# Expert weights of both layers: loads issued by SyncE in the routing phase instead of at the end of the layer norm's phase

## The diff under test

The call that issues the expert weights is taken out of SyncE's program in the layer norm's phase, where it stood between the issue of the row stores and the wait for them, and becomes SyncE's whole program in the routing phase. This is done in both layers. The same DMAs are issued in the same order; the router's small load stays where it was.

```diff
-def layernorm_phase(..., rows_dram=None, loads=None, late_loads=None, x_loaded=None):
+def layernorm_phase(..., rows_dram=None, loads=None, x_loaded=None):
...
                     sp.dma_start(rows_dram[b * SEQ:(b + 1) * SEQ, :].rearrange("(t p) d -> p t d", p=P),
                                  xn[:, b % places, :, :]).then_inc(rows_stored, 16)
-            if late_loads:
-                late_loads(sp)
             if rows_dram is not None:
                 sp.wait_ge(rows_stored, 16 * BATCH)
...
-def route_phase(nc, mix, loads, up_high, up_split, xnT, ident, to, rows_dram):
+def route_phase(nc, mix, loads, ups, down, up_high, up_split, xnT, ident, to, rows_dram):
...
         block = ctx.enter_context(nc.Block())
 
+        @block.sync
+        def _(sp):
+            loads.start(sp, ups, down)
+
...
-                            loads=lambda sp: loads.start_router(sp, w_router), late_loads=lambda sp: loads.start(sp, (w_fc,), w_proj))
-            route_phase(nc, mix, loads, up[0], up_split, xnT, ident, to, rows_dram)
+                            loads=lambda sp: loads.start_router(sp, w_router))
+            route_phase(nc, mix, loads, (w_fc,), w_proj, up[0], up_split, xnT, ident, to, rows_dram)
...
-                                loads=lambda sp: loads.start_router(sp, gate_w), late_loads=lambda sp: loads.start(sp, (w1, w3), w2))
-                route_phase(nc, mix, loads, up[0], up_split, xnT, ident, to, rows_dram)
+                                loads=lambda sp: loads.start_router(sp, gate_w))
+                route_phase(nc, mix, loads, (w1, w3), w2, up[0], up_split, xnT, ident, to, rows_dram)
```

More of the change, by code:

```diff
@@ L134, with layernorm_phase @@
 LN_CHAIN = 2 * TILES + BATCH
-def layernorm_phase(nc, tag, signals, call, x_sb, ident, xnT, rows_dram=None, loads=None, late_loads=None, x_loaded=None):
+def layernorm_phase(nc, tag, signals, call, x_sb, ident, xnT, rows_dram=None, loads=None, x_loaded=None):
     with ExitStack() as ctx:
```

## The computation

```python
x = x + L0_attn(layernorm(x))
x = x + L0_ffn(layernorm(x))       # 8 experts, 256x256 up and 256x256 down, top 2 by router
x = x + L1_attn(layernorm(x))
x = x + L1_ffn(layernorm(x))       # 16 experts, w1 and w3 256x176, w2 176x256, top 2 by router

# L1_ffn
probs = softmax(x @ gate_w)
topk_w, topk_i = top_k(probs, 2); topk_w = topk_w / sum(topk_w)
for e in range(16):
    out = out + combine[:, e:e+1] * ((silu(x @ w1[e]) * (x @ w3[e])) @ w2[e])
```

## The kernel as it stood

| | |
|---|---|
| time, median of three | 1576.54 us |
| the profiled execution's own time | 1577.35 us |
| its span in the trace | 1575.6 us |
| PE, DVE, ACT, POOL busy | 80%, 66%, 56%, 36% of the span |
| layer norm's phase of layer 1's experts, its first instruction | 1325.12 us |
| routing phase of layer 1, its first instruction | 1360.72 us |
| experts' phase of layer 1, its first instruction | 1416.32 us |
| routing phase of layer 0, its first instruction | 777.32 us |
| granted TensorE clock, mean | 0.909 |

### One profiled run, no edit

How to read it: one execution, slowest core, us unless ns; L and a number is a source line. 1 busy time by engine, 2 the same in 40 slices (tenths; PEclk the granted TensorE clock), 3 DMA queues, 4 the chain that set the end, 5 groups by cost and what they waited for, 6 DMA issues and landing times. The chain is left out here.

```text
span 1575.6 us, 28728 instructions
## 1 busy us (share of the span) xinstructions
PE 1256.7 (80%) x8627; PEld 1105.0 (70%) x8659; DVE 1046.1 (66%) x2721; ACT 882.7 (56%) x2306; POOL 561.5 (36%) x814
## 2 busy tenths in 40 slices
PE   3799999999999999999519845678888886217993
PEld 2799989899999989898318744556667675116882
DVE  6576767677676767677474445478887886285444
ACT  5455656566565556555425525577887775325541
POOL 4122322323222313222036740265554441145772
PEclk8899999999999999999659985889999998558996
DMA  4000000000000000000502351765444401802335
GB/s 131 1 21 1 21 2 20 0 20 0 15 5 0 20 0 20 0 1 1 160 21 87 101 167 44 214 83 67 56 53 53 53 0 41 234 13 67 100 102 198
DMA packets 73275, 86.39 MB, mean 55 GB/s; under 512 B 6992, under 2 KB 65792, under 8 KB 73216
## 3 DMA queue, kind: packets, MB, share of 16 engines
q1 hardware_dynamic: 64000, 60.49, 16.7%
q0 software_dynamic: 9216, 25.18, 5.3%
HBM read 61.52 MB, written 24.12 MB: 54 GB/s over the span
## 5 line engine op out<-in xcount | busy, mean ns | idle before, releaser
L454 POOL TENSOR_TENSOR l0a_probs<-l0a_probs,a_inverse 128x128 f32<-128x128 f32 x64 | 25.7, 402 | 512.1 <-DVE a_inverse L761 512.1
L663 ACT ACTIVATE l0a_probs<-a_score,a_shift 128x128 f32<-128x128 f32 (+3 forms) x256 | 134.2, 526 | 69.9 <-DVE a_shift L756 63.9
L1723 ACT ACTIVATE a_probs<-a_score,a_shift 128x128 f32<-128x128 f32 (+3 forms) x256 | 134.7, 535 | 26.3 <-DVE a_shift L1795 25.2
L1812 DVE TENSOR_TENSOR a_pT_lo<-a_turn,a_pT_hi 128x384 fp32r<-128x384 f32 (+1 forms) x192 | 113.7, 594 | 47.6 <-ACT a_pT_hi L1734 47.6
L751 DVE CUSTOM_DVE_ANT_0 a_score<-a_score,l0c_causal_row 128x128 f32<-128x128 f32 (+3 forms) x256 | 123.3, 502 | 4.3 <-PE a_score L51 1.8
L769 DVE TENSOR_TENSOR a_pT_lo<-a_turn,a_pT_hi 128x384 fp32r<-128x384 f32 (+1 forms) x192 | 114.9, 599 | 13.4 <-ACT a_pT_hi L673 11.8
L673 ACT CAST a_pT_hi<-a_turn 128x384 fp32r<-128x384 f32 (+1 forms) x192 | 97.3, 511 | 42.2 <-PE a_turn L544 41.3
L1734 ACT CAST a_pT_hi<-a_turn 128x384 fp32r<-128x384 f32 (+1 forms) x192 | 93.4, 530 | 38.8 <-PE a_turn L1639 38.8
L1795 DVE TENSOR_REDUCE a_shift<-a_score 128x1 f32<-128x128 f32 (+3 forms) x256 | 111.6, 477 | 4.3 <-PE a_score L1631 4.3
L1605 POOL TENSOR_SCALAR a_probs<-a_probs,a_inverse 128x256 f32<-128x256 f32 (+2 forms) x192 | 110.2, 592 | 0.0
L456 POOL TENSOR_SCALAR l0a_probs<-l0a_probs,a_inverse 128x256 f32<-128x256 f32 (+2 forms) x192 | 109.9, 590 | 0.0
(11 more groups left out here) (369 smaller groups left out, 4577.3 us busy)
## 6 DMA issues: line engine op xcount, KB each, us to landing
l_qs<-qk_parts SPq DMA_DIRECT2D x56, 128.0 KB, 4.6
l_ks<-qk_parts SPq DMA_DIRECT2D x56, 128.0 KB, 8.1
qk_parts<-p_parts SPq DMA_DIRECT2D x16, 384.0 KB, 3.0
l1f_up_lo<-in_L_ffn_w_dram SPq DMA_DIRECT2D x4, 1408.0 KB, 11.8
token_rows<-ln_xn SPq DMA_DIRECT2D x8, 512.0 KB, 2.9
l0me_picked<-choice_outs SPq DMA_DIRECT2D x8, 512.0 KB, 7.4
l1f_up_lo<-choice_outs SPq DMA_DIRECT2D x8, 512.0 KB, 8.1
all_x<-in_L_attn_x_dram SPq DMA_DIRECT2D x4, 512.0 KB, 5.9
```

The lines of the kernel that those rows point to most:

```text
L663: last = act.activation(probs[u % 2][:, TRI[i]:TRI[i] + (i + 1) * P], score_bank[bank][:, col:col + (i + 1) * P], ACT.Exp, bias=shift[:, u ...
L1723: last = act.activation(probs[u % 4][:, TRI[i]:TRI[i] + (i + 1) * P], score_bank[bank][:, col:col + (i + 1) * P], ACT.Exp, bias=shift[:, u ...
L1812: dve.tensor_tensor(pT[v % 2][1][:, at:at + width], turn_bank[group][:, 0:width], f32(pT[v % 2][0][:, at:at + width]), ALU.subtract).then_ ...
```

## Forecast, written ahead of the run

Where the change acts, SyncE's issuing, not arithmetic, was taken to bound the kernel. Gains of 14 us (layer 1) and 2.3 us (layer 0) sum to 16.3; 1576.5 - 16.3 = 1560.2 us, predicted as 1560.3, range 1556.5 to 1564.5.

## On the chip

Change in run time: -1.0%.

The changed kernel takes 1559.83 us (median of four runs, 1559.70 to 1560.54) against 1576.03 us of the kernel before, measured on the same chip (1573.98 to 1577.63): a ratio of 0.9895 with a 95% interval from 0.9880 to 0.9911, so 16.2 us less. The profiled execution took 1559.74 us with a span of 1558.0 us, against 1577.35 us and 1575.6 us before.

A forecast was written before the change was run, and what follows sets the result against it.

The forecast's parts named there:

- The gaps: End of layer norm, VectorE done but SyncE still issuing weights: 16.1 us in layer 1, 2.3 in layer 0, both removed.
- What was given back: Layer 1's routing: up weights land later, GpSimd's later subtractions hold VectorE; gain about 14 us, not 16.1.
- Layer 0: Layer 0's routing: weights still land before they are needed, so the 2.3 us gain is kept.
- The way to a loss: Layer 1's routing: up weights some 20 us later than reckoned, GpSimd holds the gathers, near 1580 us; slower: chance 0.03.
- the sum of the terms: Whole kernel: 14 us from layer 1 plus 2.3 us from layer 0, 16.3 us less.

## Afterwards

### Why the prediction was right

The time fell from 1576.0 to 1559.8 us; 1560.3 had been predicted (the sum behind it gives 1560.2). The main cause is that SyncE's issuing of the expert weights no longer holds the end of the layer norm's phase: in layer 1 the gap between the layer norm's last operation and the routing's first fell from 16.57 us to 0.29, in layer 0 from 2.81 to 0.30.

- **The gaps.** The prediction read them as the time from VectorE's last operation to the end of SyncE's last issue, 16.1 us and 2.3 us. Measured were 16.28 and 2.51 us. (Some 0.5 us lie between SyncE's last issue and the routing's first operation in the kernel before, and 0.3 us of gap are left in the changed one.) That it is the issuing and not the landing: with the up weights still issued in the layer norm and only the down weights moved, layer 1's routing began 0.47 us behind the end of the last up issue, while the last up weights landed only 9.0 us after that, and the gap was 8.59 us. That it is not the traffic: with the weights moved and 48 DMAs of 64 bytes issued by SyncE in their place, the gap was 11.99 us (some 0.8 us of it the landing of the last one, for which SyncE waited) and the kernel 9.4 us slower than the changed one.
- **What was given back.** The prediction said that ScalarE would wait for the up weights from about 1357 to 1365.5 us, and that GpSimd's subtractions, then later, would hold VectorE further along its chain, at a net cost of 2.1 us. ScalarE waited 9.05 us; VectorE was held for 11.8 us where it had been held for 9.3; the routing became 2.11 us longer. The weights came as reckoned: 21.2 us after the layer norm's end, where the prediction's figures give 21.3. In this, two small errors nearly cancel: the last up issue came 0.6 us later than reckoned, and it landed after 12.5 us and not 13.3, which is the longest landing and not that of the last issue. With GpSimd's subtractions cut to one element the routing took 45.70 us in the kernel before and 45.93 in the changed one, although ScalarE still waited 8.29 us there: the hold is the cause, not the wait. That the size came out at just 2.1 us is in part luck. In two other kernels with the changed routing of layer 1 (layer 1 alone changed; 48 small DMAs added in the layer norm) it became 1.3 and 1.2 us longer: GpSimd began some 0.6 us sooner on VectorE's chain and held it for 2.0 us more than before, not 2.5, and the part up to the cast was 0.6 and 0.8 us shorter, not 0.4. Before, the subtractions' first 2.5 us ran beside VectorE's searches for the top two, which were not held; after, VectorE met them at once with an operation that was. The Trainium skill ("SBUF — State Buffer", Who interferes with whom) states that VectorE's operations with two inputs in SBUF contend with GpSimd instructions that read SBUF, that casts can do so in a two-port mode, and that whoever gets the shared ports first has them for the whole instruction. The trace agrees in what was held, though in which mode the cast ran it does not show: the held operations are a cast and two-input `tensor_tensor`s, and the last of them ended 0.3 us behind GpSimd's subtractions (1374.64 us against 1374.36).
- **Layer 0.** Its weights were said to land in time. They did: ScalarE's first cast of them came 15.7 us after the routing's start (15.9 before), and the routing took 43.91 us against 44.08.
- **The way to a loss**, weights landing some 20 us later than reckoned, did not come about: the longest landing was 13.6 us, 13.3 before.
- **What was not foreseen** are differences between executions outside the change: the profiled execution of the changed kernel was 3.6 us shorter between layer 0's experts and layer 1's second layer norm, and 2.6 us longer in layer 1's experts. The first is not shown to be of the change: over six other kernels the same stretch took from 519.4 to 523.4 us with no order in what they change. The second stretch took 158.5 to 159.8 us in all the others, two of which have the changed kernel's whole program of layer 1's routing and experts; its cause stays open. That the sum of the terms, 16.3 us, meets the median's 16.2 us so closely is in part luck, since the kernel before alone ranged from 1573.1 to 1581.4 us over its runs, and the two differences outside the change nearly cancel.

The change in layer 0 by itself is shown by the trace alone; its time, 1574.9 us against 1576.5, is not clear of the scatter.

### What to carry to other kernels

Where phases end with a barrier, read for each phase which engine leaves last; if it is the queue that issues loads for the next phase, move the issues behind the barrier, as far as the next phase's first users can wait, and count the issuing time (here 20.3 us for six DMAs of 8448 KB in all) rather than the landing time. Then follow the data that now comes later to the operations that use it, and ask whom they hold: a helper's split that had partly run beside operations that are not held may now meet ones that are. Moving only the part of the issues that nobody needs soon (the down weights) gave nothing back, but kept 8.6 us of the gap, and was the worse trade here: gap and routing of layer 1 together took 62.9 us, against 58.0 with all issues moved, and the kernel 1563.6 us against 1559.8.

### What the runs showed of the hardware

- How long SyncE takes to issue a DMA depends on what is queued before it. The four up DMAs of layer 1 move 1408 KB each. In the kernel before, the first was issued in 0.51 us (0.38 in the changed one), the fourth in 4.10; from the second to the sixth the issues took 2.5 to 4.6 us each, while 325 GB/s were moving (from 1340.0 to 1360.3 us). That is 6.6 MB in 20.3 us, of the 8.65 MB (8448 KB of 1024 bytes) of all six. 48 DMAs of 64 bytes took 0.25 us each (median). It looks as if the queue took new work only as fast as it moved the old, which no run here tests by itself.

```profile
1340.00:1360.30 20.30, 1.94 (x8) 1.57 (x8) 3.87 (x6) 2.64 (x6) 0.00 (x0) 0.50 1.09 325
```

  This line is from the windows view of the kernel before: stretch, length, busy time of PE, PE weight load, DVE, ACT and POOL with instruction counts, granted clock, DMA share and GB/s. The Trainium skill ("Perfetto Trace Analysis", DMA Instruction — HWDGE (DVE, Sync)) counts an issue as over only when all its descriptors have been generated, and says that the DMA engines may start before that where more descriptors are made than their buffer holds. The long issues beside running transfers agree with it.
- VectorE's `FIND_INDEX8` and `MATCH_VALUE_LOAD` were not held by GpSimd's subtraction (0.17 and 0.07 to 0.09 us each beside it), as the timeline of the kernel before shows, where the subtractions begin at 1375.51 us; a cast of 128x32 elements was, for 3.5 us, and, with layer 1 alone changed, a `tensor_scalar` of 128x16 elements for 5.9 us. How small the held operation was made no difference here.

```profile
1375.59 0.09 DVE L1108 MATCH_VALUE_LOAD l1mr_top_at<-l1mr_top,l1mr_probs 128x8 f32 x1
1375.67 0.17 DVE L1108 FIND_INDEX8 l1mr_top_at<-l1mr_top,l1mr_probs 128x8 uint32<-128x16 f32 x1
...
1377.83 0.17 DVE L1108 FIND_INDEX8 l1mr_top_at<-l1mr_top,l1mr_probs 128x8 uint32<-128x16 f32 x1
```
